# Moving the addition of the values' bias from VectorE to TensorE, and the totals of a search from float32 to bfloat16

## The chip, the cores and the metric

The kernel runs on the 8 cores of one Trainium2 chip. Each core computes one of eight sequences of 256 tokens, and repeats the work that all sequences share (routing, keys and values of all 2,048 tokens). No core waits for another. The metric is the device time of the slowest core, in microseconds. Three runs of the kernel before gave 631.35, 631.57 and 694.6 us; the median is 631.57 us.

## The reference, cut to what matters

```python
x = x + tanh(g_xattn[0]) * long_convolution(layernorm(x), k, bias, ctx, ctx)
x = x + tanh(g_ffn[0])   * expert_choice_ffn(layernorm(x))       # 16 experts, each takes its 128 best of 2048 tokens
# layer 1, attention over the context of all 2048 tokens
kv = cond @ Wkv + bkv                    # 2048 x 1024: 512 columns of keys, 512 of values
k, v = kv[keys], kv[values]
v = fake_quantise(v, axis=tokens)        # one scale a column: the greatest |v| over all 2048 tokens, over 127
...
x = x + tanh(g_ffn[1]) * ternary_linear(layernorm(x))
```

The change touches two pieces: `+ bkv` for the 512 columns of values, and the search for the 128 best tokens of each expert. The search finds a threshold in the bit pattern of the scores, two bits a step in 15 steps: each step counts how many scores reach each of three candidates, adds the counts up over the partitions that belong to one expert, and picks the next candidates.

## The kernel before, in words

Five stages follow each other in two blocks and a joint tail. **Loading** (to about 55 us, `load_and_transpose`) reads x and the context, normalises, transposes and adds the skip term. **The convolution** (to 295 us, `convolve`) is 32 groups of float32 products. Then comes the stage that the change is about, `mix_route_and_project` (to about 500 us), and behind it the attention and the last layer (`attend`).

The middle stage is a program written out by hand in beats, b = 0, 1, 2 and so on. Each engine has a function (`sync`, `gpsimd`, `tensor`, `vector`, `scalar`) that walks through the same beats and does in each what belongs to it, in a fixed order; only semaphores tie the engines together. There are 16 tiles of 128 tokens.

- TensorE projects in every beat half of one tile (`project`, L910): two of the four chunks of 128 input columns, each a float32 product of 128x128 with 128x512, which the trace shows as two passes. A tile of values or keys takes two beats. Beats 0 to 31 project the 16 tiles of values, beats 32 to 63 those of keys. Keys get their bias by a last product of three bfloat16 rows with ones (L915).
- Beats 0 to 7 (`MIX`): TensorE turns two tiles a beat back from the transposed layout (`back`, L948), into three banks of PSUM in turn, so that `back(r)` waits until VectorE has taken tile r-3. ScalarE stages each tile ahead of that (`stage_mixed`, L1332), VectorE adds it to x (`add_mixed`, L1071) and takes the statistics (`moments`, L1077).
- Beats 8 to 15 (`ROUTE`): VectorE normalises, TensorE transposes (`norm_rows`, L961) and forms logits (L968), two tiles a beat. `norm_rows(1)` waits for `add_mixed(14)`. Beat 16 is the softmax.
- Beats 17 to 31: one step of the search a beat. VectorE does `decide` (L1133, L1135, L1137: reads the totals and forms the candidates) and then `count` (three L1126, each followed by the read of its accumulator). TensorE does `total` (L975) ahead of the beat's projection.
- Values: when a tile of values is complete, VectorE takes it from PSUM in an even beat with the bias added (`take_values`, L1243); ScalarE forms its magnitudes (`take_magnitudes`, L1341); VectorE joins them into a running maximum in the next odd beat (`reach`, L1249). Before its first tile of `MIX`, VectorE waits for the bias, which SyncE reads from memory into all 128 partitions (L818) when the stage starts.

GpSimd splits the keys' bias into three bfloat16 rows (`split_bias`, from L849) early in the stage, and places them later.

Of the kernel before, what the change touches and what calls it, by code (L numbers as in the profile page):

```python
# [17 lines left out]
P = 128  # L18
# [5 lines left out]
NC = D // P  # L24
# [32 lines left out]
def allocate(nc, ctx):  # L57
# [29 lines left out]
    m.same_expert = sb("same_expert", [P, P])  # L87
    m.tile_of = sb("tile_of", [P, NT // 2])
# [31 lines left out]
    m.later_loaded = ctx.enter_context(nc.semaphore("later_loaded"))  # L120
    m.v_rounded = ctx.enter_context(nc.semaphore("v_rounded"))
# [41 lines left out]
def allocate_windows(nc, m, ctx):  # L163

    m.windows = [ctx.enter_context(nc.sbuf_tensor(f"sb_windows_{name}", [P, T_BUFFERS, D], F32R)) for name in ("high", "low")]
    m.turned_ctx = ctx.enter_context(nc.sbuf_tensor("sb_turned_ctx", [P, 2, CB * GW], F32))

# [19 lines left out]
def allocate_later(nc, m, ctx):  # L187
# [26 lines left out]
    m.values_bias = keys[:, 0:D]  # L214
# [16 lines left out]
def load_and_transpose(nc, m, io, sem):  # L231
# [8 lines left out]
    k_stored = sem("k_parts_stored")  # L240
    stats_done = sem("stats_done")
# [38 lines left out]
    with nc.Block() as block:  # L280

        @block.sync
        def _(sp):
# [10 lines left out]
            for dst, src in gating:  # L294
                sp.dma_start(dst, src).then_inc(gates_loaded, 16)
            for t in range(GROUP):
                load_c(t)
# [6 lines left out]
            for dst, src in smalls:  # L304
                sp.dma_start(dst, src).then_inc(small_loaded, 16)
            for t in range(C_BUFFERS, NT):


                sp.wait_ge(cT_done, t - C_BUFFERS + 1)
                sp.wait_ge(skip_ready, t - C_BUFFERS + 1)  # L310
                load_c(t)
                if t == C_BUFFERS:
                    sp.wait_ge(k_low_ready, 1)
                    for part, rows in enumerate(m.k_parts_of_rows):
                        sp.dma_start(io["k_parts"][part], rows.bitcast(F32)).then_inc(k_stored, 16)
# [66 lines left out]
        def _(pool):  # L382
# [11 lines left out]

            pool.wait_ge(consts_ready, 2)
# [276 lines left out]
def mix_route_and_project(nc, m, io, sem):  # L672
# [6 lines left out]
    values_bias_loaded = sem("values_bias_loaded")  # L679
# [137 lines left out]
    def sync(sp):  # L817
        sp.dma_start(m.values_bias, io["L1_xattn_bkv"][D:2 * D].partition_broadcast(P)).then_inc(values_bias_loaded, 16)  # L818
# [18 lines left out]
    def gpsimd(pool, tail):  # L837
# [42 lines left out]

        split_bias(m.k_bias_given, m.k_bias_rest, m.k_bias_parts, k_bias_loaded, k_bias_step)
# [13 lines left out]
    def tensor(pe, tail):  # L895
        def project(n, half):
# [10 lines left out]
            for c in (2 * half, 2 * half + 1):  # L907
                for step in steps_at(2 * n + half, c % 2):
                    total(step)
                last = nc.tensor.matmul(out[:, u, :], cT[:, c, t, :], m.w_kv[:, c, column:column + D],  # L910
                                        start=(c == 0), stop=(c == NC - 1 and n < NT))
            if half and n >= NT:
                if t == 0:
                    pe.wait_ge(k_bias_step, 9)
                last = nc.tensor.matmul(out[:, u, :], m.keys_ones, m.keys_bias, start=False, stop=True)  # L915
            if half:
# [55 lines left out]
        def total(step):  # L972

            pe.wait_ge(count_ready, 3 * step + 3)
            nc.tensor.matmul(TOTAL, m.same_expert[:], m.count[:, 8:11], start=True, stop=True).then_inc(total_done, 1)  # L975
# [85 lines left out]
    def vector(dve, tail):  # L1061
# [60 lines left out]
        def count(step):  # L1122

            dve.wait_ge(cand_ready, step + 1)
            for j, reaching in enumerate((m.chosen, m.equal, m.rank)):
                nc.vector.tensor_scalar(reaching.rearrange("p a k -> p (a k)"), st, cands[:, step % 2, j:j + 1], None, ALU.is_ge, ALU.add,  # L1126
                                        accum_out=m.count[:, 8 + j:9 + j]).then_inc(count_ready, 1)
# [112 lines left out]
        def take_values(t):  # L1240

            dve.wait_ge(values_done, t + 1)
            nc.vector.tensor_tensor(m.values[:, t, :], VALUES[:, t % 2, :], m.values_bias, ALU.add).then_inc(values_taken, 1)  # L1243

# [19 lines left out]
        nc.vector.memset(m.v_top[:], 0.0).then_inc(v_step, 1)  # L1264
        nc.vector.tensor_copy(m.cand[:, 0, :], m.bits[:, 0, :]).then_inc(cand_ready, 1)
        dve.wait_ge(values_bias_loaded, 16)
        for b in range(END):
# [33 lines left out]
            if b % 2 == 0 and 2 <= b <= VALUE_BEATS:  # L1301
                take_values(b // 2 - 1)
# [22 lines left out]
    def scalar(act, tail):  # L1325
        def stage_mixed(r):
# [5 lines left out]
            nc.scalar.copy(m.mix_stage[:, r % 2, :].rearrange("p (c k) -> p c k", c=NC), mixT[:, :, r, :]).then_inc(staged, 1)  # L1332

# [35 lines left out]
        for b in range(END):  # L1369
# [13 lines left out]
            if b + 1 in REACH:  # L1383
                take_magnitudes(REACH.index(b + 1))
# [802 lines left out]
```

## Time and profile before

| | |
|---|---|
| runs | 631.35, 631.57, 694.6 us |
| profiled execution | 631.91 us |
| its span on the slowest core (core 0) | 629.8 us |
| spans of all cores | 623.8 to 629.8 us |
| PE busy | 557.7 us (89%) |
| VectorE (DVE) busy | 544.2 us (86%) |
| ScalarE (ACT) busy | 268.6 us (43%) |
| GpSimd (POOL) busy | 259.5 us (41%) |

A profile row's time is in microseconds from the start of the span. The busy times are sums over stages that are limited by different engines, so that none of them alone says what a change is worth. The time of a run is about 2.1 us more than the span, for what lies around it.

### The profile page before, as it was taken

The numbers are of one execution on the slowest core, as the hardware profiler recorded it, in microseconds if no ns is written. First come the engines' busy times: TensorE is split into PE (matmuls) and PEld (weight loads), VectorE is DVE, ScalarE is ACT, GpSimd is POOL, SyncE is SP. The second block draws the span as 40 slices with busy tenths as digits, with TensorE's granted clock in tenths as the row PEclk, the third lists the DMA queues.
The fourth block names the chain that finished last, engine by engine and source line by source line (L and its number), as shares of the span: only waits on it lengthen the run. The fifth ranks groups of instructions, "written<-read, shape, count | busy, mean of one in ns | idle before, by whom it ended". The sixth has DMA issues, their size and how long they took to land. (4 is left out here: it accounts for less than half of the span.)

```text
span 629.6 us, 8677 instructions; the slowest of 8 cores (623.8 to 629.8 us)
## 1 busy us (share of the span) xinstructions
PE 557.7 (89%) x3297; PEld 379.9 (60%) x3297; DVE 544.2 (86%) x814; ACT 268.6 (43%) x295; POOL 259.5 (41%) x168
## 2 busy tenths in 40 slices
PE   1687499999999999997989998898999879878998
PEld 1454378888888888885558643344444445555565
DVE  2398799999999999998996449999798899999993
ACT  1286222322322322321333211115556569899991
POOL 0257696757656666730220000027667740300300
PEclk9989699999999999999999999998999889999999
DMA  6936334646455444440200500000000100000000
GB/s 176 266 97 150 133 51 109 92 106 100 89 99 107 88 93 97 103 86 18 72 2 1 185 1 1 1 1 1 0 2 0 68 0 2 2 2 1 3 18 18
DMA packets 24050, 38.37 MB, mean 61 GB/s; under 512 B 3557, under 2 KB 8421, under 8 KB 24010
## 3 DMA queue, kind: packets, MB, share of 16 engines
q1 hardware_dynamic: 24010, 37.83, 26.0%
q8 instruction: 26, 0.43, 0.3%
q14 instruction: 14, 0.11, 0.1%
HBM read 37.14 MB, written 0.69 MB: 60 GB/s over the span
## 5 line engine op out<-in xcount | busy, mean ns | idle before, releaser
L521 POOL TENSOR_TENSOR sb_region_c<-sb_region_a,sb_region_b 128x2048 f32<-128x2048 f32 x31 | 116.4, 3754 | 54.2 <-DVE sb_kv_low L619 53.4
L603 PE MATMUL psum<-sb_kv_high,sb_windows_high 128*128 128x512 f32 x320 | 125.4, 392 | 9.7 <-DVE sb_kv_low L619 9.7
L557 ACT CAST sb_kv_high<-sb_region_c 128x2048 fp32r<-128x2048 f32 (+1 forms) x35 | 61.5, 1761 | 159.6 <-PE psum L603 147.6
L910 PE MATMUL psum<-sb_region_d,sb_region_b 128*128 128x512 f32 x256 | 126.3, 618 | 3.3 <-DVE sb_work L1217 3.3
L603 PE MATMUL psum<-sb_kv_low,sb_windows_high 128*128 128x512 f32 x320 | 125.2, 391 | 0.0
L603 PE MATMUL psum<-sb_kv_high,sb_windows_low 128*128 128x512 f32 x320 | 125.2, 391 | 0.0
L1732 DVE TENSOR_SCALAR_CACHE_REDUCE sb_work<-psum,sb_small 128x1024 f32<-128x1024 f32 x64 | 79.6, 1276 | 0.5 <-PE psum L1535 0.2
L619 DVE TENSOR_TENSOR sb_kv_low<-sb_region_c,sb_kv_high 128x1792 fp32r<-128x1792 f32 (+1 forms) x34 | 77.1, 2269 | 2.0 <-ACT sb_kv_high L557 1.9
L603 PEld LDWEIGHTS psum<-sb_kv_high,sb_windows_high 128*128 128x128 f32 x320 | 60.5, 189 | 23.5 <-issue 10.9
L655 DVE TENSOR_TENSOR sb_region_c<-psum,sb_turned_ctx 128x2048 f32<-128x2048 f32 x31 | 71.0, 2292 | 2.7
L660 DVE TENSOR_REDUCE sb_region_a<-sb_region_c 128x256 f32<-128x2048 f32 x31 | 70.5, 2274 | 0.0
L910 PEld LDWEIGHTS psum<-sb_region_d,sb_region_b 128*128 128x128 f32 x256 | 45.2, 195 | 41.1 <-issue 37.3
L603 PEld LDWEIGHTS psum<-sb_kv_high,sb_windows_low 128*128 128x128 f32 x320 | 60.5, 189 | 12.7
L603 PEld LDWEIGHTS psum<-sb_kv_low,sb_windows_high 128*128 128x128 f32 x320 | 60.5, 189 | 12.6
L2032 ACT ACTIVATE sb_region_b<-sb_work,sb_small 128x2048 int16<-128x2048 f32 x32 | 64.2, 2006 | 7.4 <-DVE sb_small L1747 6.2
L871 POOL TENSOR_TENSOR sb_work<-sb_work 128x512 f32<-128x512 f32 x8 | 9.3, 1162 | 81.9 <-ACT sb_work L1355 81.9
L1546 PEld LDWEIGHTS psum<-sb_ident,sb_region_b 128*128 128x128 f16 x512 | 30.0, 97 | 18.2 <-issue 13.3
L1546 PE MATMUL psum<-sb_ident,sb_region_b 128*128 128x128 f16 x512 | 33.7, 219 | 4.7 <-ACT sb_region_b L2040 3.8
L573 POOL TENSOR_TENSOR sb_kv_low<-sb_region_c,sb_kv_high 128x256 fp32r<-128x256 f32 (+1 forms) x32 | 27.7, 866 | 18.0 <-ACT sb_kv_high L557 18.0
L2040 ACT CAST sb_region_b<-psum 128x1024 bf16<-128x1024 int16 x32 | 32.0, 1001 | 2.1 <-PE psum L1546 2.1
L1341 ACT ACTIVATE sb_keys<-sb_region_c 128x512 f32<-128x512 f32 x16 | 10.1, 631 | 51.3 <-DVE sb_region_c L1243 51.3
L393 POOL TENSOR_TENSOR sb_x<-sb_x,sb_region_c 128x512 f32<-128x512 f32 x16 | 21.7, 1377 | 16.0 <-DVE sb_region_c L354 16.0
(246 smaller groups left out, 837.8 us busy)
## 6 DMA issues: line engine op xcount, KB each, us to landing
sb_windows_high<-k_parts SPq DMA_DIRECT2D x32, 256.0 KB, 3.9
sb_windows_low<-k_parts SPq DMA_DIRECT2D x32, 256.0 KB, 4.4
sb_x<-x SPq DMA_DIRECT2D x4, 1024.0 KB, 13.0
sb_region_c<-ctx SPq DMA_DIRECT2D x16, 256.0 KB, 7.5
sb_turned_ctx<-ctx_turned SPq DMA_DIRECT2D x32, 128.0 KB, 2.1
sb_region_d<-L_xattn_Wkv SPq DMA_DIRECT2D x1, 2048.0 KB, 9.2
sb_keys<-L_ffn_weight SPq DMA_DIRECT2D x1, 1024.0 KB, 6.2
sb_x<-L_ffn_expert_w SPq DMA_DIRECT2D x1, 1024.0 KB
```

The costliest lines, as they stand in the source:

```text
L521: return engine.tensor_tensor(four(m.kv[:, g % 2, :])[:, cbs], v[:, cbs, g, :].unsqueeze(2).to_broadcast(shape), c[:, cbs, g, :].unsqueeze ...
L557: nc.scalar.copy(m.kv_high[:, u, lo * WIDE:hi * WIDE], m.kv[:, u, lo * WIDE:hi * WIDE]).then_inc(kv_high, 1)
L573: nc.gpsimd.tensor_tensor(m.kv_low[:, u, chunk], m.kv[:, u, chunk], m.kv_high[:, u, chunk].bitcast(F32), ALU.subtract).then_inc(kv_low_las ...
L603: last = nc.tensor.matmul(m.psum[:, NC * u + lc, :], weights, rows[:, u, chunk], start=(mc == 0 and n == 0), stop=(mc == lc and n == len(p ...
L619: nc.vector.tensor_tensor(m.kv_low[:, u, chunk], m.kv[:, u, chunk], m.kv_high[:, u, chunk].bitcast(F32), ALU.subtract).then_inc(kv_low, 1)
L655: nc.vector.tensor_tensor(four(m.z), four(y), turned(g).unsqueeze(2).to_broadcast([P, CB, GW, GW]), ALU.mult).then_inc(gated, 1)
L660: nc.vector.tensor_reduce(out[:, :, g, :], four(m.z), AX.X, ALU.add).then_inc(mixed, 1)
L910: last = nc.tensor.matmul(out[:, u, :], cT[:, c, t, :], m.w_kv[:, c, column:column + D], start=(c == 0), stop=(c == NC - 1 and n < NT))
L1546: last = nc.tensor.transpose(T[i][:, j * P:(j + 1) * P], m.n_int[:, h % 2, i * half + j * P:i * half + (j + 1) * P].bitcast(FP16), m.ident ...
L1732: nc.vector.tensor_scalar(m.s_drained[:, h % 2, u * half:(u + 1) * half], S[u], m.q_scale[:, h:h + 1], None, ALU.mult, ALU.min, accum_out= ...
L2032: nc.scalar.activation(m.n_int[:, h % 2, :], m.s_drained[:, h % 2, :], ACT.Exp, bias=m.bias[:, h % 2:h % 2 + 1], scale=-1.0, accum_out=m.s ...
L2040: nc.scalar.copy(m.pT[:, h % 2, 0:half], T[0].bitcast(I16)).then_inc(pT_first, 1)
```

## The change

The bias of the values no longer meets the values on VectorE. In the loading stage SyncE reads the 512 numbers into one partition, GpSimd splits them into three bfloat16 rows (high part, then the rest's high part, then the rest of that), and SyncE writes the three rows to a new tensor in memory. At the start of the middle stage SyncE reads them back into three partitions, in place of the read into 128. TensorE ends each tile of values with one more product, ones of 3x128 with the rows of 3x512, as the keys' tiles already have. What is then in PSUM is complete, and ScalarE copies it out ahead of the magnitudes. VectorE's `take_values` and its wait for the bias are gone. In the search, VectorE writes its three counts to a bfloat16 tile, and TensorE multiplies them with a bfloat16 copy of the 0/1 matrix `same_expert`, which VectorE makes once at the start of the stage. Counts of at most 256 are exact in bfloat16.

```diff
 # loading stage, SyncE
+            sp.dma_start(m.v_bias_rest[:], io["L1_xattn_bkv"][D:2 * D].unsqueeze(0)).then_inc(bias_loaded, 16)
...
             for dst, src in smalls:
                 sp.dma_start(dst, src).then_inc(small_loaded, 16)
+            sp.wait_ge(bias_split, 5)
+            sp.dma_start(io["values_bias_parts"].unsqueeze(0), m.v_bias_split[:]).then_inc(m.v_bias_stored, 16)
 # loading stage, GpSimd, ahead of everything else
+            rest, parts = m.v_bias_rest[:], m.v_bias_split[:]
+            pool.wait_ge(bias_loaded, 16)
+            for n in range(3):
+                nc.gpsimd.tensor_copy(parts[:, n, :], rest).then_inc(bias_split, 1)
+                if n < 2:
+                    pool.wait_ge(bias_split, 2 * n + 1)
+                    nc.gpsimd.tensor_tensor(rest, rest, parts[:, n, :], ALU.subtract).then_inc(bias_split, 1)
+                    pool.wait_ge(bias_split, 2 * n + 2)
             pool.wait_ge(consts_ready, 2)
             deviations(0)
 # middle stage, SyncE
-        sp.dma_start(m.values_bias, io["L1_xattn_bkv"][D:2 * D].partition_broadcast(P)).then_inc(values_bias_loaded, 16)
+        sp.wait_ge(m.v_bias_stored, 16)
+        sp.dma_start(m.values_bias, io["values_bias_parts"]).then_inc(values_bias_loaded, 16)
 # GpSimd
+        nc.gpsimd.memset(m.values_ones, 1.0).then_inc(values_ones_set, 1)
 # TensorE, project
-                                        start=(c == 0), stop=(c == NC - 1 and n < NT))
-            if half and n >= NT:
-                if t == 0:
+                                        start=(c == 0), stop=False)
+            if half:
+                if n == 0:
+                    pe.wait_ge(values_bias_loaded, 16)
+                    pe.wait_ge(values_ones_set, 1)
+                if n == NT:
                     pe.wait_ge(k_bias_step, 9)
-                last = nc.tensor.matmul(out[:, u, :], m.keys_ones, m.keys_bias, start=False, stop=True)
-            if half:
+                ones, bias = (m.values_ones, m.values_bias) if n < NT else (m.keys_ones, m.keys_bias)
+                last = nc.tensor.matmul(out[:, u, :], ones, bias, start=False, stop=True)
                 last.then_inc(done, 1)
 # TensorE, total
-            nc.tensor.matmul(TOTAL, m.same_expert[:], m.count[:, 8:11], start=True, stop=True).then_inc(total_done, 1)
+            nc.tensor.matmul(TOTAL, m.same_expert16[:], m.reaching[:], start=True, stop=True).then_inc(total_done, 1)
 # VectorE, count
-                                        accum_out=m.count[:, 8 + j:9 + j]).then_inc(count_ready, 1)
+                                        accum_out=m.reaching[:, j:j + 1]).then_inc(count_ready, 1)
 # VectorE, the rest
-        def take_values(t):
-            dve.wait_ge(values_done, t + 1)
-            nc.vector.tensor_tensor(m.values[:, t, :], VALUES[:, t % 2, :], m.values_bias, ALU.add).then_inc(values_taken, 1)
...
+        nc.vector.tensor_copy(m.same_expert16[:], m.same_expert[:])
         nc.vector.tensor_copy(m.cand[:, 0, :], m.bits[:, 0, :]).then_inc(cand_ready, 1)
-        dve.wait_ge(values_bias_loaded, 16)
...
-            if b % 2 == 0 and 2 <= b <= VALUE_BEATS:
-                take_values(b // 2 - 1)
 # ScalarE
+        def take_values(t):
+            act.wait_ge(values_done, t + 1)
+            nc.scalar.copy(m.values[:, t, :], VALUES[:, t % 2, :]).then_inc(values_taken, 1)
...
             if b + 1 in REACH:
+                take_values(REACH.index(b + 1))
                 take_magnitudes(REACH.index(b + 1))
```

## Rows read from the trace of the kernel before

**Rows 1.** Busy time by engine in three stretches of core 0: window, length, engines (instructions), clock
```profile
295.00:324.00 29.00, 24.44 (x105) 14.41 (x106) 24.18 (x51) 11.56 (x20) 6.61 (x10) 0.94 0.17 45
324.00:358.00 34.00, 34.00 (x220) 26.29 (x219) 20.50 (x39) 10.41 (x19) 3.88 (x5) 1.00 0.27 87
...
371.00:406.50 35.50, 30.90 (x88) 12.82 (x87) 33.82 (x154) 4.36 (x7) 0.00 (x0) 1.00 0.00 1
```

**Rows 2.** Timeline, core 0, stage start: start, length, engine, instruction [idle before, releaser]
```profile
299.84 0.60 PE L948 MATMUL psum<-sb_ternary,sb_region_c 128*128 128x128 f32 x4
...
300.26 1.41 DVE L1071 SCALAR_TENSOR_TENSOR sb_x<-psum,sb_gates,sb_x 128x512 f32<-128x512 f32 x2 [4.46 <-DMA sb_keys<-L_xattn_bkv]
...
303.34 1.04 PE L948 MATMUL psum<-sb_ternary,sb_region_c 128*128 128x128 f32 x8
...
303.98 1.14 ACT L1332 COPY sb_region_c<-sb_region_a 128x512 f32<-128x512 f32 x2 [1.54 <-PE psum L948]
```

**Rows 3.** Timeline, core 0, beats 2 to 8 of the middle stage
```profile
304.68 0.73 DVE L1071 SCALAR_TENSOR_TENSOR sb_x<-psum,sb_gates,sb_x 128x512 f32<-128x512 f32 x1
...
305.93 1.04 PE L948 MATMUL psum<-sb_ternary,sb_region_c 128*128 128x128 f32 x8
...
307.18 0.68 DVE L1243 TENSOR_TENSOR sb_region_c<-psum,sb_keys 128x512 f32<-128x512 f32 x1
...
307.77 0.75 DVE L1071 SCALAR_TENSOR_TENSOR sb_x<-psum,sb_gates,sb_x 128x512 f32<-128x512 f32 x1
...
322.58 0.75 DVE L1071 SCALAR_TENSOR_TENSOR sb_x<-psum,sb_gates,sb_x 128x512 f32<-128x512 f32 x1
...
323.47 0.63 PE L961 MATMUL psum<-sb_ident,sb_region_c 128*128 128x128 f32 x4 [1.01 <-DVE sb_x L1071]
```

**Rows 4.** Core 3: its line in the list of cores, and its timeline, beats 2 to 7
```profile
core 3: 629.6 us, clock 0.973
...
304.54 1.04 PE L948 MATMUL psum<-sb_ternary,sb_region_c 128*128 128x128 f32 x8
...
305.18 0.75 DVE L1071 SCALAR_TENSOR_TENSOR sb_x<-psum,sb_gates,sb_x 128x512 f32<-128x512 f32 x1
...
323.09 0.75 DVE L1071 SCALAR_TENSOR_TENSOR sb_x<-psum,sb_gates,sb_x 128x512 f32<-128x512 f32 x1
```

**Rows 5.** Timeline, core 0: a keys' tile ends, its bias, the next product
```profile
420.54 0.19 PEld L910 LDWEIGHTS psum<-sb_region_d,sb_region_b 128*128 128x128 f32 x1 [0.24 <-issue]
...
421.49 0.38 PE L915 MATMUL psum<-sb_x 3*128 3x512 bf16 x1
...
421.81 1.12 PE L1008 MATMUL psum<-sb_v_top,sb_ones 128*128 128x512 f32 x2
```

**Rows 6.** Timeline, core 0: one step of the search with a take, and the next decide
```profile
380.69 0.69 DVE L1243 TENSOR_TENSOR sb_region_c<-psum,sb_keys 128x512 f32<-128x512 f32 x1
380.83 0.39 PE L975 MATMUL psum<-sb_count,sb_same_expert 128*128 128x3 f32 x2 [0.27 <-DVE sb_work L1126]
...
381.30 0.15 DVE L1133 TENSOR_SCALAR_CACHE_REDUCE sb_reached<-psum 128x3 f32<-128x3 f32 x1
...
382.00 0.48 DVE L1126 TENSOR_SCALAR_CACHE_REDUCE sb_choice<-sb_choice,sb_cand 128x256 f32<-128x256 f32 x1
...
383.82 0.16 DVE L1133 TENSOR_SCALAR_CACHE_REDUCE sb_reached<-psum 128x3 f32<-128x3 f32 x1
```

**Rows 7.** Timeline, core 0: eight passes of an expert product, twelve of the projection
```profile
359.02 5.40 PE L990 MATMUL psum<-sb_x 128*128 128x512 f32 x8
...
406.31 5.40 PE L910 MATMUL psum<-sb_region_d,sb_region_b 128*128 128x512 f32 x12
```

**Rows 8.** Timeline, core 0: the loading stage, and a subtraction of the keys' bias split
```profile
14.84 1.02 POOL L386 TENSOR_TENSOR sb_rstd<-sb_var_eps,sb_minus_half 128x4 f32<-128x4 f32 x1 [14.41 <-DVE sb_shift L337]
...
29.40 0.72 ACT L483 CAST sb_region_d<-sb_region_d 32x640 fp32r<-32x640 f32 x1 [10.05 <-DMA sb_region_d<-k_reversed]
...
300.94 1.15 POOL L851 TENSOR_TENSOR sb_keys<-sb_keys 3x512 f32<-3x512 f32 x1
```

More of the change, by code:

```diff
@@ L87, in allocate @@
     m.same_expert = sb("same_expert", [P, P])
+    m.same_expert16 = sb("same_expert16", [P, P], BF16)
+    m.reaching = sb("reaching", [P, 3], BF16)
     m.tile_of = sb("tile_of", [P, NT // 2])
@@ L120, in allocate @@
     m.later_loaded = ctx.enter_context(nc.semaphore("later_loaded"))
+    m.v_bias_stored = ctx.enter_context(nc.semaphore("values_bias_parts_stored"))
     m.v_rounded = ctx.enter_context(nc.semaphore("v_rounded"))
@@ L166, in allocate_windows @@
     m.turned_ctx = ctx.enter_context(nc.sbuf_tensor("sb_turned_ctx", [P, 2, CB * GW], F32))
+    m.v_bias_rest = ctx.enter_context(nc.sbuf_tensor("sb_values_bias_rest", [1, D], F32))
+    m.v_bias_split = ctx.enter_context(nc.sbuf_tensor("sb_values_bias_split", [1, 3, D], BF16))
 def load_windows(sp, m, io, g):
@@ L213, in allocate_later @@
     keys = sb("keys", [P, 8192])
-    m.values_bias = keys[:, 0:D]
+    m.values_bias, m.values_ones = keys[0:3, 0:D // 2].bitcast(BF16), keys[0:3, D // 2:D // 2 + P // 2].bitcast(BF16)
     m.magnitudes = keys[:, D:3 * D].rearrange("p (u n) -> p u n", u=2)
@@ L240, in load_and_transpose @@
     k_stored = sem("k_parts_stored")
+    bias_loaded = sem("values_bias_loaded")
+    bias_split = sem("values_bias_split")
     stats_done = sem("stats_done")
@@ L672, in mix_route_and_project @@
 def mix_route_and_project(nc, m, io, sem):
-    values_bias_loaded = sem("values_bias_loaded")
+    values_bias_loaded = sem("values_bias_parts_loaded")
+    values_ones_set = sem("values_ones_set")
     weight_loaded = sem("last_weight_loaded")
@@ L2182 @@
     io["k_parts"] = nc.dram_tensor("k_parts", (2, NG, ROW), F32).ap()
+    io["values_bias_parts"] = nc.dram_tensor("values_bias_parts", (3, D), BF16).ap()
     io["out"] = nc.dram_tensor("out", (SEQ, D), F32, kind="ExternalOutput").ap()
```

## The prediction, as it was put on record

> **What bounds the kernel now.** I read the spans of the cores first, then busy time by stretch, then the timeline inside each stretch of the middle stage. Whole-kernel shares say only that TensorE and VectorE are both near 90%; the stretches say who leads where [rows 1]. In beats 0 to 7 (295 to 324) VectorE and TensorE are equally busy and both idle at the start. In the routing beats (324 to 358) TensorE is busy 34.00 of 34.00 us: whatever it gets on top there is paid in full. In the search (371 to 406.5) VectorE is busy 33.82 of 35.50 us and TensorE 30.90: VectorE sets the pace. The timeline then tells what ended each wait. At the start VectorE stands 4.46 us until the bias has landed and begins at 300.26 [rows 2]. From `add_mixed(4)` at 304.68 to `add_mixed(14)` at 322.58 it runs back to back, and its end releases TensorE's `norm_rows(1)` at 323.47 after 1.01 us of idling [rows 3]. So beat 8 starts when VectorE gets there, and from there TensorE leads until the first total.
>
> **The start and beats 0 to 7.** Two things leave VectorE: the wait and the takes. The wait is worth less than its 4.46 us, because the next thing that is late is TensorE's `back(4)`. It starts at 303.34 now; a beat of two turns and one half tile is 305.93 - 303.34 = 2.59 us [rows 2, 3]. `back(2)` runs at 299.84, so without the wait for VectorE `back(4)` could start at 302.43, and with the new bias product at the end of beat 1 (0.41, below) at 302.84. A turn is done 0.64 us after it starts, read from ScalarE's release at 303.98. So `add_mixed(4)` moves from 304.68 to about 303.5, by 1.2 us. From there to `add_mixed(14)` it is 17.90 us, with three takes in it (tiles 0 to 2); a take's slot is 307.77 - 307.18 = 0.59 us, so 1.77 go. The fourth take of the eight beats' values falls into beat 8, where TensorE leads. `add_mixed(14)` then starts at 303.5 + 16.1 = 319.6 instead of 322.6: 3.0 us earlier on core 0. TensorE can keep up: two beats cost it 2 x 2.59 + 0.41 = 5.6 us, the same as VectorE's two beats without the take (6.2 - 0.6). That equality is the thin place of this forecast.
>
> **Core 3 is the one that decides.** Its span is 629.6 us, only 0.2 shorter than core 0's, and there TensorE's `back(4)` at 304.54 released `add_mixed(4)` at 305.18 (again 0.64 later), without VectorE having been late [rows 4]. So the wait hid nothing there, and the bias product in beat 1 even costs 0.41: 305.6. With 16.1 us to `add_mixed(14)`, that starts at 321.7 instead of 323.09: 1.4 us earlier.
>
> **The bias product** is in the trace already, for the keys. The last weight load of a tile at 420.54 is followed by that pass and the one ahead of it; a pass takes 0.43 (twelve in 5.40 with the drain, [rows 7]), so the tile's last pass ends at 421.40; the next product starts at 421.81 [rows 5]. It costs TensorE 0.41 us: its own columns and what its neighbours lose beside it. The Trainium skill ("TensorE: Matmul & The Clock Gate", Back-to-back issue gap) would give an isolated product of 512 columns 216 ns; by that the four of the routing beats would cost 0.9 us and not 1.6, and both cores would gain 0.8 us more. I take the row, since it holds the neighbours too. Bounds are 0.32 (421.49 to 421.81) and 0.41.
>
> **Routing beats 8 to 15.** Four tiles end there (beats 9, 11, 13, 15), TensorE has no idle time, so 4 x 0.41 = 1.6 us are lost. The four takes that leave VectorE there give nothing: it is busy 20.50 of 34 us. ScalarE gets a copy and had 10.41 of 34.
>
> **Search.** `decide` needs the total. In a step with a take the last count ends at 380.69, the total's two passes run 380.83 to 381.22, `decide` starts at 381.30 and the take fills just that time [rows 6]. Taking the take away alone would give 0 to 0.08. What gives something is that the bfloat16 total has one pass, not two: half of 0.39 is 0.2 us. Bounds are 0 (if the latency of one pass is all there is) and 0.6 (if the answer came at once). So 2.52 becomes 2.3 in the seven steps with a take inside the search; in the eight others `reach` fills the same time, as before. That is 7 x 0.2 = 1.4 us. The first total, which waits for TensorE, gives 0.2 once, the last 0.1 to 0.2. TensorE has room: a step's four passes, the total and the bias are 1.72 + 0.2 + 0.41 = 2.33 us, no more than the 2.3 of the shortened step (what is over, the slack of `reach` behind it takes up); two steps are 4.25 against 4.8. The twelve passes and this step's four are of one kind, 0.43 each.
>
> **End of the values.** Behind the last total TensorE runs twelve passes without a stop to the turn of the maximum [rows 7]; the sixteenth bias is among them: 0.41 lost. The sixteenth take is not on this path.
>
> **Costed at nothing.** GpSimd's split in the loading stage is at most five operations of 1.15 us [rows 8], so 5.75 us ahead of `deviations(0)` (at 14.84 now); even if the bias landed only then, the first normalisation would be at most 5.75 us late. It is covered by ScalarE's wait for the reversed filter until 29.40, 10.05 us long [rows 8]; without that cover it would cost those 5.75 us at most, and less by as much as the bias lands ahead of 14.84. Two more issues on SyncE's queue stand ahead of transfers that are limited by the memory, and their wait for the split is over by then; the reads of context tiles 8 onwards queue behind it. The read of the three rows replaces a larger one at the head of the queue and is needed only at 302.4. VectorE's cast of the matrix lies in its wait at the start. ScalarE's copies (about 0.6 each, as L1332's 1.14 for two [rows 2]) lie in a ScalarE that is 12% to 40% busy; TensorE needs the bank back two beats later.
>
> **The sum.** Core 0: 3.0 - 1.6 + 0.2 + 1.4 + 0.1 - 0.4 = 2.7 us, to 627.1. Core 3: 1.4 - 1.6 + 0.2 + 1.4 + 0.1 - 0.4 = 1.1 us, to 628.5. Core 3 is then the slowest, and the slowest core gains 629.8 - 628.5 = 1.3 us. The profiled execution took 631.91, 0.34 over the median of the three; by it the changed kernel would take 630.6, by the median of 631.57 it is 630.3 us. The keys' half and the attention are the same work and move forward as a whole.
>
> **Rivals.**
> - TensorE takes the lead (slower). Its place is the odd beats; it decides once a bias product costs more than about 0.5 us, or mixing types makes the float32 pass behind a bfloat16 total slower. Then core 3 gets nothing in beats 0 to 7, the search keeps its 5.05 us for two steps, and 0.4 + 1.6 + 0.4 us are added: about 634.0. For it speaks the equality above; against it the keys' beats, which hold the same product. Chance 0.12.
> - The clock moves. On core 0 eight passes took 5.40 us at 359, where twelve took as much at 406 [rows 7]: four passes' worth, 1.7 us, went to the lower of TensorE's levels (1.2 instead of 2.4 GHz) behind the narrow logits. If the shifted schedule escapes it on the slowest cores, 628.6; if it meets one more, 632.0. The skill's same page (The HAM clock gate) says that the gate's window runs freely and so its moments vary; that is the reason to hold it as a case of its own. Chance 0.2, half each way.
> - VectorE's relief carries further: the answer of the total comes faster than half, or the slowest core of a run is one of core 0's kind with the full wait. Then 2.7 to 4.5 us: 627.0 to 628.9. Chance 0.16.
> - A cover fails in the loading stage or the three rows come late: 1 to 3 us slower, 632 to 633. Chance 0.05.
> - The forecast, 629.3 to 631.2: chance 0.47.
>
> The range from 627.0 to 633.0 leaves out the far ends of the first and third rival. Faster or slower by over 2% (12.6 us, about what a measurement of this kernel tells from no change) is out of reach of every term: all sixteen takes and the whole wait together are 13.9 us, and most of that is covered; 0.01 and 0.02 are for what I have not seen.
>
> **What would show it.** Right: VectorE's first L1071 near 297 on core 0; `norm_rows(1)` about 3 us earlier on core 0 and 1.4 on core 3; the beats of routing that end a tile 4.7 us and not 4.3; in the search steps alternating 2.3 and 2.5; the three-row product 32 times at 0.38; TensorE idle for ScalarE's copy nowhere. Wrong: search steps that stay at 2.5 with VectorE idle ahead of L1133, or a PE that is never idle there; an L483 later than 29.4; `back` waiting for ScalarE in beats 2 to 7.

## The result and the profile after

The changed kernel took 630.68 us (median of 11 runs) beside 632.09 us of the kernel before on the same chip: ratio 0.9977, 95% interval 0.9968 to 0.9986. Measured again on another chip the ratio was 0.9998 (0.9983 to 1.0012). So it gains between nothing and 0.3%, some 0.1 to 1.4 us by the two ratios, with the second interval reaching to both sides of no change. That is far less than 2% either way. (The comparisons leave disturbed runs out.) The profiled execution took 630.83 us.

The list of cores, two of its lines; core 0 was the slowest before, core 3 is it now.

```profile
core 0: 625.9 us, clock 0.967
...
core 3: 629.0 us, clock 0.965
```

The forecast was 630.3 us and the measured time is near it. The stages did not go as forecast. The first view is the busy time by stretch, columns as in [rows 1], here of core 3 (beats 0 to 7, routing, search):

```profile
297.00:326.00 29.00, 28.77 (x125) 16.57 (x124) 25.50 (x58) 13.43 (x24) 7.55 (x11) 0.92 0.12 37
326.00:360.00 34.00, 34.00 (x205) 24.47 (x205) 15.80 (x27) 10.88 (x21) 3.01 (x5) 0.99 0.32 86
373.00:406.50 33.50, 30.11 (x78) 10.50 (x77) 30.14 (x147) 8.52 (x14) 0.00 (x0) 1.00 0.00 1
```

In beats 0 to 7 TensorE is busy 28.77 of 29 us and VectorE 25.50: TensorE is now almost never idle, while VectorE is, mostly at the start. Which of them sets the pace is read from the timelines and the experiments below; the shares alone don't say it. Routing is TensorE's as before. In the search both are busy 30.1 of 33.5 us.

**The start, timeline of TensorE on core 0** (start, length, instruction, [idle before, releaser]):

```profile
292.63 1.94 PE L972 MATMUL psum<-sb_ternary,sb_region_c 128*128 128x128 f32 x8 [4.40 <-ACT sb_region_c L1349]
294.37 3.62 PE L931 MATMUL psum<-sb_region_d,sb_region_b 128*128 128x512 f32 x4
297.78 1.23 PE L972 MATMUL psum<-sb_ternary,sb_region_c 128*128 128x128 f32 x8
...
300.66 0.38 PE L940 MATMUL psum<-sb_keys 3*128 3x512 bf16 x1
300.98 1.09 PE L972 MATMUL psum<-sb_ternary,sb_region_c 128*128 128x128 f32 x8
```

Two rows of the kernel before for the same place:

```profile
295.89 1.94 PE L948 MATMUL psum<-sb_ternary,sb_region_c 128*128 128x128 f32 x8 [4.41 <-ACT sb_region_c L1332]
297.62 2.39 PE L910 MATMUL psum<-sb_region_d,sb_region_b 128*128 128x512 f32 x4
```

The first four passes take 3.62 us instead of 2.39. TensorE comes out of 4.4 us of idling in both, and its granted clock is then at the lower level (1.2 GHz, 0.50 in the windows). Before, it is 0.50 up to 298.6 us and 1.00 behind, a rise 2.7 us after the first pass; after, it is 0.50 up to 298.1 us, 5.5 us after the first pass. Over the eight cores of both executions `back(2)` goes with that rise: it starts 3.9 to 4.0 us after the first pass where the clock rises at 2.7, 4.3 us where it rises at 3.5 to 4.1, and 5.1 to 5.2 us where it rises at 5.1 to 5.9. So `back(2)` starts 5.15 us after the first pass instead of 3.95 ([rows 2]: 299.84), and VectorE, which no longer waits for the bias, waits for that:

```profile
293.76 1.60 DVE L1095 SCALAR_TENSOR_TENSOR sb_x<-psum,sb_gates,sb_x 128x512 f32<-128x512 f32 x2 [1.09 <-PE psum L972]
...
298.61 0.75 DVE L1095 SCALAR_TENSOR_TENSOR sb_x<-psum,sb_gates,sb_x 128x512 f32<-128x512 f32 x1 [2.65 <-PE psum L972]
...
301.67 0.75 DVE L1095 SCALAR_TENSOR_TENSOR sb_x<-psum,sb_gates,sb_x 128x512 f32<-128x512 f32 x1 [0.45 <-PE psum L972]
...
317.92 0.75 DVE L1095 SCALAR_TENSOR_TENSOR sb_x<-psum,sb_gates,sb_x 128x512 f32<-128x512 f32 x1
```

The third row is `add_mixed(4)`, 9.0 us after TensorE's first pass; before it was 8.8. The last is `add_mixed(14)`: 25.3 us, before 26.7 ([rows 3], both less 295.89).

**Routing, TensorE on core 0:** the logits of two tiles in beat 8, then a half tile that ends with its bias, the logits behind it, and the next half tile.

```profile
321.00 1.85 PE L992 MATMUL psum<-sb_router_w,sb_region_c 128*128 128x16 f32 x16
...
323.61 1.88 PE L931 MATMUL psum<-sb_region_d,sb_region_b 128*128 128x512 f32 x4
325.42 0.38 PE L940 MATMUL psum<-sb_keys 3*128 3x512 bf16 x1
325.74 1.96 PE L992 MATMUL psum<-sb_router_w,sb_region_c 128*128 128x16 f32 x16
327.54 1.07 PE L985 MATMUL psum<-sb_ident,sb_region_c 128*128 128x128 f32 x8
...
328.60 3.50 PE L931 MATMUL psum<-sb_region_d,sb_region_b 128*128 128x512 f32 x4
```

The same place in the kernel before, core 0:

```profile
323.94 1.88 PE L910 MATMUL psum<-sb_region_d,sb_region_b 128*128 128x512 f32 x4
325.66 1.85 PE L968 MATMUL psum<-sb_router_w,sb_region_c 128*128 128x16 f32 x16
```

The product starts 1.81 us after the four passes ahead of it (325.42 - 323.61), where the logits before started 1.72 us after them (325.66 - 323.94); the product keeps the next back by 0.32 us; and the sixteen logits behind it take 1.96 us instead of 1.85. Together 0.09 + 0.32 + 0.11 = 0.52 us. The row at 328.60 shows the other cost: four passes at 3.50 us instead of 1.88. The windows say why (last numbers: clock, DMA share, GB/s):

```profile
326.00:330.00 4.00, 4.00 (x28) 3.20 (x28) 2.54 (x5) 1.75 (x4) 0.00 (x0) 0.86 0.01 2
330.00:334.00 4.00, 4.00 (x21) 2.77 (x20) 0.00 (x0) 0.44 (x1) 0.00 (x0) 0.71 0.02 4
334.00:338.00 4.00, 4.00 (x24) 2.54 (x22) 3.28 (x7) 1.07 (x2) 0.00 (x0) 1.00 0.00 0
```

TensorE was busy all the time and the granted clock fell for some 3 us behind narrow products. Over the stage it costs 1.7 us (table below), and it happened on three of eight cores in this stage; on no core before.

**Search, core 0:** the last count of a step, the total, the next `decide`, and the one after; the first row is the `decide` ahead.

```profile
371.02 0.15 DVE L1157 TENSOR_SCALAR_CACHE_REDUCE sb_reached<-psum 128x3 f32<-128x3 f32 x1
...
372.53 0.47 DVE L1150 TENSOR_SCALAR_CACHE_REDUCE sb_work<-sb_choice,sb_cand 128x256 f32<-128x256 f32 x1
...
373.08 0.18 PE L999 MATMUL psum<-sb_reaching,sb_same_expert 128*128 128x3 bf16 x1 [0.44 <-DVE sb_work L1150]
...
373.29 0.16 DVE L1157 TENSOR_SCALAR_CACHE_REDUCE sb_reached<-psum 128x3 f32<-128x3 f32 x1 [0.27 <-PE psum L999]
...
375.81 0.15 DVE L1157 TENSOR_SCALAR_CACHE_REDUCE sb_reached<-psum 128x3 f32<-128x3 f32 x1
```

One pass instead of two, 0.18 us instead of 0.39 [rows 6]. The step that lost its take lasts 2.27 us (373.29 from 371.02), the one with `reach` 2.52.

**The end of the values and the loading stage.** Behind the last total:

```profile
403.74 0.38 PE L940 MATMUL psum<-sb_keys 3*128 3x512 bf16 x1
404.05 3.70 PE L931 MATMUL psum<-sb_region_d,sb_region_b 128*128 128x512 f32 x8
407.68 0.38 PE L940 MATMUL psum<-sb_x 3*128 3x512 bf16 x1
408.00 0.66 PE L1026 MATMUL psum<-sb_ident,sb_v_top 128*128 128x128 f32 x4
```

The first product is the added one. In the loading stage, core 0, GpSimd's `deviations(0)` follows the split, and ScalarE waits for the filter as before (8.31 us, to 26.24):

```profile
12.29 0.60 POOL L408 CAST sb_values_bias_split<-sb_values_bias_rest 1x512 bf16<-1x512 f32 x1
13.13 1.02 POOL L396 TENSOR_TENSOR sb_rstd<-sb_var_eps,sb_minus_half 128x4 f32<-128x4 f32 x1 [0.25 <-DVE sb_shift L347]
...
26.24 0.72 ACT L501 CAST sb_region_d<-sb_region_d 32x640 fp32r<-32x640 f32 x1 [8.31 <-DMA sb_region_d<-k_reversed]
```

**All cores.** One core's rows mix the change with where the clock stood. So I read the first or last row of five instructions on each of the eight cores and took means, one profiled execution of each kernel (us). "Beats 0-7" is from the issue of the first transfer of the middle stage to the first logits, "routing" from there to the first product of the experts, "experts" from the end of routing to the first total, "keys" from the turn of the maximum to the first scores. Some of the marks are read to a tenth of a microsecond, so a mean of stages is good to about 0.03 us. The last column is the mean span of the eight cores over the timed runs, as a difference from the kernel before on the same chip.

| kernel | beats 0-7 | routing | experts | search | end of values | keys | timed |
|---|---|---|---|---|---|---|---|
| before | 29.96 | 32.32 | 12.25 | 35.34 | 5.74 | 89.6 | |
| changed | 28.79 | 34.99 | 12.05 | 33.52 | 6.20 | 89.6 | |
| changed, again | 28.89 | 35.20 | 12.05 | 33.54 | 6.19 | 89.6 | -0.7 |
| totals only | 30.12 | 32.31 | 12.47 | 34.92 | 5.79 | 89.9 | +0.5 |
| values only | 28.88 | 35.25 | 12.25 | 35.11 | 6.29 | 88.6 | +1.4 |
| no values' product | 28.06 | 32.31 | 11.84 | 33.54 | 5.67 | 88.2 | -5.7 |
| wait moved | 29.68 | 32.31 | 12.90 | 35.32 | 5.74 | 89.4 | -0.1 |
| split and store only | 29.84 | 32.31 | 12.69 | 35.31 | 5.75 | 89.3 | +0.3 |
| product first | 30.24 | 33.74 | 12.56 | 33.50 | 5.70 | 89.0 | -1.3 |
| shared | 28.74 | 32.30 | 11.41 | 33.50 | 5.70 | 88.8 | -4.1 |
| shared, again | 28.74 | 32.32 | 11.42 | 33.52 | 5.67 | 88.8 | -4.2 |
| shared, float32 totals | 28.64 | 32.31 | 12.05 | 35.16 | 5.74 | 89.8 | -1.9 |
| shared, routing products | 28.12 | 34.59 | 11.84 | 33.52 | 5.69 | 88.2 | -1.5 |

Routing, experts and keys take values 1.7 us apart on single cores of one kernel (34.4 and 36.1; 11.2, 12.9 and 14.6; 88.2 and 89.9). These are the falls of the clock, four passes' worth each, as in [rows 7]. Search and end are the same on every core to 0.1 us.

### The profile page after: what moved, and what is told of

Read it like the earlier page. It is cut to its first block and busy times, and to the rows that moved or that the text cites. A ratio compares the mean times of both kernels' runs of the same rounds, so it can differ in the third digit from the quotient of the medians.

```text
span 629.0 us, 8688 instructions; the slowest of 8 cores (624.1 to 629.0 us)
## 1 busy us (share of the span) xinstructions
PE 561.4 (89%) x3298; PEld 380.5 (60%) x3298; DVE 536.5 (85%) x799; ACT 277.6 (44%) x311; POOL 263.4 (42%) x174
## 3 DMA queue, kind: packets, MB, share of 16 engines
q1 hardware_dynamic: 23876, 37.58, 36.1%
## 5 line engine op out<-in xcount | busy, mean ns | idle before, releaser
L621 PEld LDWEIGHTS psum<-sb_kv_high,sb_windows_low 128*128 128x128 f32 x320 | 60.6, 189 | 12.9
L1569 PEld LDWEIGHTS psum<-sb_ident,sb_region_b 128*128 128x128 f16 x512 | 32.2, 102 | 18.0 <-issue 12.9
L1569 PE MATMUL psum<-sb_ident,sb_region_b 128*128 128x128 f16 x512 | 35.9, 226 | 4.4 <-ACT sb_region_b L2063 3.8
L1558 PE MATMUL psum<-sb_keys,sb_region_d 96*128 96x512 bf16 x64 | 20.6, 405 | 5.1 <-DVE sb_work L1755 5.1
```

Of the source, the lines that this page charges most:

```text
L621: last = nc.tensor.matmul(m.psum[:, NC * u + lc, :], weights, rows[:, u, chunk], start=(mc == 0 and n == 0), stop=(mc == lc and n == len(p ...
L1569: last = nc.tensor.transpose(T[i][:, j * P:(j + 1) * P], m.n_int[:, h % 2, i * half + j * P:i * half + (j + 1) * P].bitcast(FP16), m.ident ...
```

## The experiments

**The totals alone.** The values are as before; the counts and the matrix are bfloat16.

```diff
-            nc.tensor.matmul(TOTAL, m.same_expert[:], m.count[:, 8:11], start=True, stop=True)
+            nc.tensor.matmul(TOTAL, m.same_expert16[:], m.reaching[:], start=True, stop=True)
...
-                                        accum_out=m.count[:, 8 + j:9 + j]).then_inc(count_ready, 1)
+                                        accum_out=m.reaching[:, j:j + 1]).then_inc(count_ready, 1)
```

> The kernel before with only the search's totals in bfloat16; VectorE still takes the values and adds the bias. Theory A (a take fills the time in which the total is formed, so the shorter total is only worth something once the take is gone): the fifteen totals span 35.2 to 35.3 us as before, steps stay at 2.51 and 2.54 us, time within 0.3 us of the kernel before. Rival B (the total's latency is itself on the path in every step): 0.1 to 0.2 us a step, 33.3 us for the fifteen, time 1.5 to 2 us shorter.

Ratio 1.0000 (0.9988 to 1.0012). The fifteen steps take 34.92 us instead of 35.34, a little less than theory A's 35.2 and far from rival B's 33.3. Timeline, core 0, a step with its take:

```profile
378.41 0.69 DVE L1245 TENSOR_TENSOR sb_region_c<-psum,sb_keys 128x512 f32<-128x512 f32 x1
378.55 0.18 PE L977 MATMUL psum<-sb_reaching,sb_same_expert 128*128 128x3 bf16 x1 [0.43 <-DVE sb_work L1128]
...
379.01 0.15 DVE L1135 TENSOR_SCALAR_CACHE_REDUCE sb_reached<-psum 128x3 f32<-128x3 f32 x1
```

The total is done 0.2 us sooner and `decide` follows the take, which runs until then. The shorter total buys 0.4 us over all steps, and more only together with the other half.

**The values alone.** The other half: bias product and ScalarE's copy, with float32 totals (the lines above undone).

> The changed kernel with float32 totals as before. Theory A: steps without a take fall only from 2.51 to about 2.45 us, the search spans 34.9 to 35.3 us, the routing beats cost 2.0 us more than before (four bias products at 0.5), the end of the values 0.5 more, beats 0 to 7 about 0.7 less: 1.3 to 2 us slower than the kernel before if nothing else changed. Rival C (what the change gained came from the loading stage, not from the middle one): the same 1.4 us come off again, so that it is level with the kernel before within 0.5 us. Rival B: search 33.5 us, time as the changed kernel.

Ratio 1.0031 (1.0015 to 1.0047): slower, by 2 us on the slowest core. The search is 35.11 us. Timeline, core 0:

```profile
380.81 0.38 PE L999 MATMUL psum<-sb_count,sb_same_expert 128*128 128x3 f32 x2 [0.27 <-DVE sb_work L1150]
...
381.23 0.16 DVE L1157 TENSOR_SCALAR_CACHE_REDUCE sb_reached<-psum 128x3 f32<-128x3 f32 x1 [0.48 <-PE psum L999]
```

VectorE has no take and stands 0.48 us for a total of two passes; after the change it stands 0.27. So the take filled a wait, as the forecast had it. The parts give 0.4 and 0.2 us in the search, together 1.8. It takes both.

**No product for the values.** The changed kernel, but TensorE does not add the values' bias (the values lack it); the keys' stays.

```diff
-                                        start=(c == 0), stop=False)
+                                        start=(c == 0), stop=(c == NC - 1 and n < NT))
...
-                last = nc.tensor.matmul(out[:, u, :], ones, bias, start=False, stop=True)
+                if n >= NT:
+                    last = nc.tensor.matmul(out[:, u, :], m.keys_ones, m.keys_bias, start=False, stop=True)
```

> The changed kernel without the bias product of the values on TensorE (the values lack their bias; everything else is done). It prices the product. Theory A: a tile's end costs 0.47 to 0.5 us wherever TensorE leads, so the routing beats fall from 34.3 to 32.3 us, the end of the values from 6.2 to 5.7, beats 0 to 7 by 1 us or a little more, and the search by 0: 3 to 4 us below the changed kernel, about 627. Rival D (the product costs its 0.3 us only, the rest of the 2.0 us in the routing beats is the clock): 1.5 to 2 us below.

Ratio 0.9900 (0.9887 to 0.9914). By the ratios that is 5 to 6 us below the changed kernel, where theory A had 3 to 4. Routing is back at 32.31 us on all cores (2.7 us less in the mean, 0.7 of it falls of the clock), beats 0 to 7 lose 0.7, the end 0.5, and the keys 1.4, falls of the clock again. Windows of core 3, beats 0 to 7 and routing:

```profile
296.00:325.00 29.00, 27.69 (x124) 16.95 (x123) 25.88 (x58) 13.60 (x24) 7.83 (x11) 0.92 0.12 37
325.00:357.00 32.00, 32.00 (x200) 24.21 (x199) 15.52 (x26) 11.25 (x22) 2.71 (x5) 1.00 0.36 92
```

TensorE now has 1.3 us of slack in the first stretch and still none in the second. There the product costs TensorE 0.46 us: two of its beats take 5.65 us with it and 5.19 without. But from `add_mixed(4)` to `add_mixed(14)` it is 16.2 us in both kernels, with VectorE back to back: there a product in every other beat is free, since VectorE needs the time anyway. The 0.7 us of that stage lie ahead of `add_mixed(4)`: the product of beat 1, and a `back(2)` 0.2 us sooner in this execution. In routing four products cost 2.0 us where the clock stands (34.33 against 32.31 us), 0.5 each, and falls of the clock on top. So the sixteen products take back most of what the rest of the change gives: without them the ratio is 0.990, with them 0.998 to 1.000.

**Sharing the takes.** That points to a version: leave the product out where TensorE leads, and let VectorE take the tile there, as it idles. VectorE takes tiles 3 to 7 (routing) and 15 (behind the last total), with a float32 bias of its own that is read at the stage's start. It needs it in beat 8; TensorE's first product waits for it too, but did not idle there on any core. ScalarE takes the other ten, behind a product.

```diff
+    TAKEN_HERE = [3, 4, 5, 6, 7, 15]
...
+        sp.dma_start(m.values_bias_all, io["L1_xattn_bkv"][D:2 * D].partition_broadcast(P)).then_inc(values_bias_loaded, 16)
...
+                                        start=(c == 0), stop=(c == NC - 1 and n in TAKEN_HERE))
...
-                    pe.wait_ge(values_bias_loaded, 16)
+                    pe.wait_ge(values_bias_loaded, 32)
...
+                if n not in TAKEN_HERE:
                     ones, bias = (m.values_ones, m.values_bias) if n < NT else (m.keys_ones, m.keys_bias)
                     last = nc.tensor.matmul(out[:, u, :], ones, bias, start=False, stop=True)
...
+            nc.vector.tensor_tensor(m.values[:, t, :], VALUES[:, t % 2, :], m.values_bias_all, ALU.add).then_inc(taken_here, 1)
```

> The changed kernel, but the tiles of values 3 to 7 and 15 are taken by VectorE with the bias added as before, in the routing beats where VectorE idles, and get no bias product; the other ten go as in the changed kernel. Theory A: routing beats back to 32.3 us (2.0 less), end of the values 5.7 (0.5 less), beats 0 to 7 0 to 0.4 less, search 33.5 as in the changed kernel: 2.3 to 2.9 us below the changed kernel, about 628. Rival C (middle stage does not decide): no more than 0.5 us below. Rival E (VectorE's takes delay the normalised tiles for TensorE in the routing beats): routing 33 us or more.

Ratio 0.9931 (0.9912 to 0.9949). On another chip:

> The sharing version once more: VectorE takes tiles 3 to 7 (whose products would stand in the routing beats) and tile 15 (whose product would stand behind the last total) with a float32 bias of its own, ScalarE takes the other ten behind a bias product. Theory (the product is paid where TensorE is without a gap, 0.5 us each, and the falls of the clock in the routing beats go with it): routing beats 32.3 us on every core, search 33.5, end of the values 5.7, and a time 3.5 to 5 us under the kernel before, ratio 0.992 to 0.995. Rival (the first look at it was luck of the clock or of the chip): ratio 0.997 to 1.000.

Ratio 0.9932 (0.9918 to 0.9945). It beats both kernels, by 4.3 us against the kernel before (by the ratio). Core 0, the three stretches of [rows 1]:

```profile
295.00:324.00 29.00, 28.32 (x121) 16.57 (x119) 24.94 (x56) 12.58 (x22) 6.73 (x11) 0.91 0.15 46
324.00:355.00 31.00, 31.00 (x205) 24.28 (x204) 17.86 (x29) 9.83 (x18) 3.79 (x5) 1.00 0.33 87
370.00:403.50 33.50, 30.18 (x77) 10.66 (x77) 30.21 (x144) 7.36 (x13) 0.00 (x0) 1.00 0.00 1
```

Routing stays at 32.3 us with a clock of 1.00, the search has its 33.5. Of the 4.2 us in the mean of the cores, 1.2 come from beats 0 to 7 and 1.8 from the search; most of the rest is fewer falls of the clock in the experts and keys (0.8 each by the table). The last part I can show but not claim as the edit's own.

**Sharing, with float32 totals:** the lines of the first experiment undone in the sharing version.

> The sharing version with the counts, the matrix of equal experts and so the totals in float32 (two passes for each total). Theory (the search needs both parts: without the take VectorE waits for the answer of the total, and only the shorter total brings it sooner): the fifteen steps take about 35.1 us instead of 33.5, everything else stays, and the time is 1.6 to 1.8 us above the sharing version. Rival (the take that left VectorE is what shortens the step, the total's passes lie beside the first half of `reach`): search at 33.5 to 34 us, time within 0.5 us of the sharing version.

Ratio 0.9966 (0.9949 to 0.9982), 2.3 us more in the mean of the cores. The search is 35.16 us, so the theory's 1.6 to 1.8 us hold in their stage; in the profiled execution 0.6 and 1.0 us more lie in the experts and keys, again the clock. Core 0:

```profile
377.38 0.39 PE L1017 MATMUL psum<-sb_count,sb_same_expert 128*128 128x3 f32 x2 [0.27 <-DVE sb_work L1168]
...
377.80 0.16 DVE L1175 TENSOR_SCALAR_CACHE_REDUCE sb_reached<-psum 128x3 f32<-128x3 f32 x1 [0.48 <-PE psum L1017]
```

The same 0.48 us as in the values alone. The totals, worth 0.4 us in the search by themselves, are worth 1.6 us there once the take is gone.

**Sharing, with the products back in routing.**

```diff
-    TAKEN_HERE = [3, 4, 5, 6, 7, 15]
+    TAKEN_HERE = [3, 15]
```

> The sharing version, but with tiles 4 to 7 given back to ScalarE: their four bias products stand in the routing beats 9, 11, 13 and 15 again; VectorE still takes tiles 3 and 15. Theory (the product costs 0.5 us there and a fall of the clock on some cores): routing beats 34.3 us on about half of the cores and 36.1 on the rest, against 32.3; the time 2.0 to 3.0 us above the sharing version. Rival (the forecast's 0.41 us each and no fall): routing 33.9 us on all cores, time 1.6 us above the sharing version.

Ratio 0.9995 (0.9982 to 1.0008), 2.7 us more in the mean of the cores and 4.0 by the two ratios. Routing lasts 34.3 us on seven cores and 36.1 on one. Windows of core 1 and of core 2:

```profile
323.00:357.00 34.00, 34.00 (x216) 25.25 (x215) 16.59 (x32) 11.39 (x21) 3.71 (x5) 1.00 0.39 86
```

```profile
324.00:360.00 36.00, 36.00 (x219) 26.07 (x217) 17.04 (x34) 11.40 (x21) 3.71 (x5) 0.95 0.28 82
```

The rival's 33.9 us occurs on no core. The theory expected a fall on half of the cores; it was one. Four products undo most of the sharing version.

**The wait alone.** The kernel before, with its wait for the bias moved behind the first adds.

```diff
         def take_values(t):
+            if t == 0:
+                dve.wait_ge(values_bias_loaded, 16)
...
-        dve.wait_ge(values_bias_loaded, 16)
```

> The kernel before with VectorE's wait for the values' bias moved from its start to its first take, nothing else. Theory A: beats 0 to 7 fall from 29.15 to about 28.4 us on the mean, since VectorE then starts at TensorE's first tile; routing 32.3, search 35.3 and end 5.7 as before; time 0.5 to 1.5 us shorter. Rival F (TensorE sets beats 0 to 7 and the wait was hidden): 29.1 us, no change.

Ratio 1.0000 (0.9988 to 1.0011). The 0.5 to 1.5 us of theory A did not come. VectorE starts 2.5 us sooner (0.9 us instead of 3.4 after TensorE's first pass, means), `add_mixed(4)` and the first logits only 0.3 us sooner, and the time shows nothing of that. The timeline of core 0 shows the wait that took its place:

```profile
296.09 1.60 DVE L1071 SCALAR_TENSOR_TENSOR sb_x<-psum,sb_gates,sb_x 128x512 f32<-128x512 f32 x2 [1.22 <-PE psum L948]
...
300.75 0.75 DVE L1071 SCALAR_TENSOR_TENSOR sb_x<-psum,sb_gates,sb_x 128x512 f32<-128x512 f32 x1 [2.46 <-PE psum L948]
```

**Split and store alone.** The kernel before, with the read of the bias row, GpSimd's split, the store and SyncE's wait, and nothing that uses them.

> The kernel before with the loading stage's part of the change alone: the row read, GpSimd's split, the three rows written to memory; nothing uses them. Theory A: nothing, since ScalarE's wait for the filter covers GpSimd's five operations; time and the middle stage's start within 0.3 us. Rival C: the start of the middle stage and the time 0.5 to 1.4 us earlier (or later, if the split is not covered).

Ratio 1.0001 (0.9992 to 1.0010), every stage within 0.5 us. The cover of the loading stage holds.

**The product first.** The changed kernel, with a values' product at the head of its tile instead of the end.

```diff
+                if c == 0 and n < NT:
+                    nc.tensor.matmul(out[:, u, :], m.values_ones, m.values_bias, start=True, stop=False)
...
-                                        start=(c == 0), stop=False)
+                                        start=(c == 0 and n >= NT), stop=(c == NC - 1 and n < NT))
```

> The changed kernel with a tile's bias product ahead of its first chunk and not behind its last one, for the values only. In the search it then follows the bfloat16 total directly. Theory G (the 0.5 us are the product's 0.3 and what two changes between float32 and bfloat16 lose): 0.5 us a tile in the routing beats as before, 34.3 us, but less in the search, where it shares the change with the total; since the search has TensorE to spare, the time stays within 0.5 us of the changed kernel. Rival H (the end of a tile is what is dear, as the next weights wait): routing falls to 33.3 us or less and the time by 1 us or more.

Ratio 0.9997 (0.9986 to 1.0009), no gain beside the changed kernel on the same chip (0.9998). Routing is 33.74 us on all cores, but only three products stand in it now; the fourth went ahead of the first logits and another behind the end of routing. (33.74 - 32.31) / 3 = 0.48 us each: the place within the tile hardly changes the price. Beats 0 to 7 are 1.4 us longer for the fifth product and for the first one, which runs at the lower clock and puts `back(2)` at 5.6 us after TensorE's first pass instead of 4.9 (means). None of the eight cores had its fall in routing.

**The changed kernel again**, on another chip.

> The changed kernel once more, on the chip of the other runs of this call, for the mean over the cores as well as the slowest one. Theory A (middle stage only: beats 0 to 7 1.0 us less, routing 2.0 more, search 1.8 less, end of the values 0.5 more): the mean over the cores falls by 0.3 to 0.5 us, the stages as in the first trace; the slowest core gains more than the mean (1.3 against 0.5 us), because VectorE's first tile no longer waits 2.4 to 4.7 us for a transfer, a different time on each core. Rival C (loading stage or chance): mean and slowest core gain alike.

Ratio 0.9998 (0.9983 to 1.0012); the stages repeat to 0.2 us, routing is 34.3 us on four cores and 36.1 on four. The mean span fell by 0.7 us and the slowest core's by no more, which is not what theory A had.

## Why the prediction was right, and where not

The time and the range came out, and the sign as far as it can be told from no change. Several steps did not, and they cancelled: that the number fits is in part luck.

- **The wait at the start: the step that failed.** The forecast took `back(2)` at 299.84 as fixed and let `back(4)` follow it; that gave 1.2 us on core 0. But where `back(2)` is depends on when the clock rises behind the idling. Over the eight cores it stood 4.0 to 5.1 us after TensorE's first pass before, and 3.9 to 5.2 after. Core 0 of the kernel before had the earliest of its execution. The wait by itself was worth 0.3 us. In the changed kernel `add_mixed(4)` even came 0.5 us later than before in the mean, counted from the first pass (8.69 against 8.21): `back(2)` was 0.3 us later and the product in beat 1 costs 0.46, against the 0.3 of the wait. The Trainium skill ("TensorE: Matmul & The Clock Gate", The HAM clock gate) has the gate's window run freely, so that the moment varies. The trace agrees: the rise came 2.7 to 5.1 us after the first pass on the cores of the kernel before. The forecast had used this only for the narrow logits.
- **The takes of beats 0 to 7: right.** From `add_mixed(4)` to `add_mixed(14)` 17.9 us became 16.3 on core 0 (forecast 16.1), and TensorE and VectorE nearly tie there (two beats of TensorE take 5.65 us, 5.6 in the forecast). So in beats 0 to 7 the gain was 1.2 us in the mean, 1.4 on core 0 (forecast 3.0) and nothing on core 3 (forecast 1.4).
- **Core 3 decides: wrong.** It was a property of one execution. In 34 runs of the kernel before on the chip of the repeat each of the eight cores was the slowest at least twice. From the start of the middle stage to the end of the kernel core 3 lost 1.5 us (334.2 against 332.7); its span fell only because that stage began 2.0 us sooner. The mean over the cores is the better account: -1.2 + 2.7 - 0.2 - 1.8 + 0.5 = 0.0 us, and the timed mean of the repeat was -0.7. The mean span of the cores scatters by 0.8 us (standard deviation of the eleven runs of the repeat), so the sum of one execution can't tell the two apart.
- **The product: mis-sized.** 0.41 us each was the forecast, 0.32 to 0.41 the bounds. Routing measures 0.50, the end of the values 0.5 (5.67 without the product, 6.20 with it), beats 0 to 7 0.46. The reading of [rows 5] left out what the work behind the product loses (0.05 to 0.11 us). The kernel before shows that too, in the keys' beats of core 0: four passes without a product ahead of them let the next start after 1.71 us, four behind a product after 1.82.

```profile
422.77 1.88 PE L910 MATMUL psum<-sb_region_d,sb_region_b 128*128 128x512 f32 x4
424.48 1.06 PE L937 MATMUL psum<-sb_identb,sb_work 128*96 128x128 bf16 x16
...
427.56 1.98 PE L910 MATMUL psum<-sb_region_d,sb_region_b 128*128 128x512 f32 x4
429.38 1.06 PE L937 MATMUL psum<-sb_identb,sb_work 128*96 128x128 bf16 x16
```

By the Trainium skill's isolated gap of 216 ns ("TensorE: Matmul & The Clock Gate", Back-to-back issue gap) four would cost 0.9 us. The trace has 2.0, and the measurement decides.

- **Routing fully paid: right**, 2.0 us where 1.6 stood. **The clock** cost 0.7 to 0.9 us more there in the mean. In the four kernels with all four products in the odd beats of routing, 12 of 32 cores had a fall there; in the nine others, 0 of 72. Part of that is a move and not a loss: 10 of these 12 cores had no fall in the experts, where 5 of 8 had one in the kernel before, and the experts got 0.2 us shorter. The forecast had it as a rival of either sign; in routing it has one.
- **The search: right in mechanism and nearly in size.** 2.27 and 2.52 us a step (forecast 2.3 and 2.5), 1.8 us over all (forecast 1.4 + 0.2).
- **The end**, 0.46 us more, the product's 0.5 less a little for the shorter last total (forecast 0.4), and **the loading stage** at nothing: right.
- **The rivals.** Of "TensorE takes the lead" two signs came: a product costs its bound of 0.5 us, and core 3 gained nothing in beats 0 to 7, though there because `back(2)` came 5.15 us after the first pass instead of 4.33. Its time did not come, since the search gained all the same. VectorE's relief carried no further.

**Still open:** why the falls come with the products. Only their count is shown, not what sets them off. And whether the change itself makes the clock rise later at the stage's start: `back(2)` was late (4.8 us or more) on 6 of 8 cores in the changed kernel, its repeat and the values alone, on 3 or 4 in the kernel before, the totals alone, the wait and the split alone, but also on 4 without the values' product, on 5 or 6 in the sharing version and on 2 in the one with routing products.

## What to carry to other kernels

Moving an addition from an engine that waits to one that doesn't is a trade by place: the product cost nothing where VectorE needed the time anyway, 0.5 us a time where TensorE had no gap, so choose the engine tile by tile and not once for the kernel. Two edits that are each worth little can be one gain when one fills the wait that the other shortens; try them together before dropping either. Read a stage over all cores before taking one core's wait, or its rank as the slowest, as the kernel's.

## What the runs showed of the hardware

- A bfloat16 product of 3x128 with 3x512 between float32 passes costs TensorE 0.46 us ahead of turns (two beats of 5.65 us instead of 5.19) and 0.50 ahead of narrow logits (routing 34.33 us instead of 32.31, for four), though its row says 0.38 and the next starts 0.32 after it: the passes behind it are slower as well.
- The granted clock falls while TensorE is busy in every microsecond (0.71 over 330 to 334 us, TensorE busy 4.00 of 4.00), behind the logits' products of 16 columns; each fall cost 1.7 us (routing 34.4 and 36.1 us on single cores).
- Behind 4.4 us of idling the return to 2.4 GHz moved `back(2)` by up to 1.2 us between cores of one execution (3.9 to 5.2 us after the first pass, with the clock rising 2.7 to 5.9 us after it).
- VectorE read a total of one bfloat16 pass 0.21 us after it started (373.08 to 373.29), and one of two float32 passes 0.42 us after (380.81 to 381.23).
